# Low halves of two weight blocks, the context and the second tokens from VectorE to GpSimd, with the order of steps laid anew, in a decoder layer on eight cores

### What is the reference?

```python
# x, ctx_2048: (16, 256, 512)
# 1. differential self-attention, 16 heads, two 16-wide q/k per head
p1, p2 = softmax(q1 @ k1.T * 0.25), softmax(q2 @ k2.T * 0.25)
attn = p1 @ v - lambda_full * (p2 @ v)           # v: 32 wide
attn = attn * rsqrt(mean(attn**2) + 1e-5) * subln_weight * (1 - LAMBDA_INIT)
x = layernorm(x + attn @ Wo.T)
# 2. cross-attention over channels: batch x (256 channels, 512 long), 16 heads of 16, with biases
x = layernorm(x + (Wo2 @ (softmax(q2.T @ k2 * 0.25) @ v2) + bo))     # k2, v2 from ctx_2048
# 3. ternary feed-forward, 512 -> 2048 -> 512
scale = mean(|W|) + 1e-8;  Wq = clip(round(W / scale), -1, 1) * scale  # up, gate, down
x = layernorm(x + (silu(x @ up.T) * (x @ gate.T)) @ down.T)
```

### What does the change do?

The low halves of the self-attention output weights (`W:5`), the cross-attention weights (`W:6`), both batches' context (`CSL:0`, `CSL:1`) and the second batch's tokens (`XSL:1`) are computed on GpSimd. For the two weight blocks ScalarE first scales the f32 source in place with a second pass, and GpSimd then does a plain subtraction. `UGP` becomes two steps (up, gate) that other work can stand between; from its first block on, `S` has two PSUM banks and the other products two. The lists of all engines are laid anew. The work on TensorE is the same.

```diff
@@ ORDER_TEXT, "dve", the head of the list
-        W:0 XSL:0 W:1-3 QKL:0.0 W:4 BS QKL:0.1-3 W:5 CSL:0 A:0.1.0-7 A:0.1.12-14 VVL:0.0 T:0.1.0-1 A:0.1.8 XSL:1
-        VVL:0.1 W:6 A:0.1.15 A:0.1.9-11 A:0.1.16 T:0.1.2 A:0.1.17 QKL:1.0 A:0.1.18-24 T:0.1.3 A:0.1.25 QKL:1.1
+        W:0 XSL:0 W:1-2 QKL:0.0-1 W:3-4 QKL:0.2-3 A:0.1.0-7 A:0.1.12-13 BS T:0.1.0-1 A:0.1.14 A:0.1.8 VVL:0.0 A:0.1.15
+        A:0.1.9 VVL:0.1 LAM A:0.1.10-11 A:0.1.16 T:0.1.2 A:0.1.17-22 QKL:1.0 A:0.1.23-26 T:0.1.3 A:0.1.27-28 QKL:1.1
...
@@ "act", the head
-        W:0 XS:0 W:1-3 QK:0.0 W:4 QK:0.1-2 BS QK:0.3 W:5 CS:0 VV:0.0 XS:1 VV:0.1 W:6 S:0.1.0.0-1 S:0.1.1.0-1
-        S:0.1.2.0-1 QK:1.0 AVE:0.1.0 S:0.1.3.0-1 AVE:0.1.1 WA:0 S:0.1.4.0-1 S:0.1.5.0-1 AVE:0.1.2 S:0.1.6.0-1
+        W:0 XS:0 W:1-3 QK:0.0-1 W:4 CS:0 QK:0.2-3 BS VV:0.0-1 XS:1 W:5-6 S:0.1.0.0-1 S:0.1.1.0-1 S:0.1.2.0-1
+        S:0.1.3.0-1 S:0.1.4.0 QK:1.0 AVE:0.1.0 S:0.1.4.1 S:0.1.5.0-1 AVE:0.1.1 WA:0-1 AVE:0.1.2 S:0.1.6.0-1 S:0.1.7.0
...
@@ "pe", the head
-        QKP:0.0.0-1 QKP:0.1.0-1 QKP:0.2.0-1 BT QKP:0.3.0-1 VVP:0.0.0 VVP:0.1.0 VVP:0.0.1 A:0.1.0-7 A:0.1.12-14
-        VVP:0.1.1 T:0.1.0-1 A:0.1.8 A:0.1.15 A:0.1.9-10 S:0.1.0.0-1 S:0.1.1.0 QKP:1.0.0 S:0.1.1.1 S:0.1.2.0 QKP:1.0.1
+        QKP:0.0.0-1 QKP:0.1.0-1 QKP:0.2.0-1 QKP:0.3.0 BT QKP:0.3.1 VVP:0.0.0 VVP:0.1.0 VVP:0.0.1 VVP:0.1.1 A:0.1.0-7
+        A:0.1.12-13 QKP:1.0.0 T:0.1.0-1 A:0.1.14 A:0.1.8 A:0.1.15 A:0.1.9-11 QKP:1.0.1 S:0.1.0.0-1 S:0.1.1.0
...
@@ "pool", "sp", the heads
-        SUB:0.1.0-9 R1B:0.0 R1N:0.0 SUB:0.1.10 R1B:0.1 R1N:0.1 SUB:0.1.11-15 SUB:1.1.0-2 R1B:0.2 R1N:0.2 R1B:0.3
+        CSL:0 XSL:1 W:5-6 SUB:0.1.0-9 R1B:0.0 R1N:0.0 SUB:0.1.10-11 R1B:0.1 SUB:0.1.12 R1N:0.1 SUB:0.1.13-15
...
-        XT:0 LWO XC:0 OPS:0.1.0.1 OPS:0.1.0.0 LWX XT:1 OPS:0.1.1.1 OPS:0.1.1.0 T:0.1.0-1 WD:0 T:0.1.2 WD:1-2 T:0.1.3
-        WD:3 OPS:1.1.0.1 OPS:1.1.0.0 WD:4-5 T:0.1.4 WD:6-11 T:1.1.0 OPS:1.1.1.1 OPS:1.1.1.0 WD:12-15 T:1.1.1 LOADX:0
+        XT:0 XC:0 LWO OPS:0.1.0.1 OPS:0.1.0.0 XT:1 LWX OPS:0.1.1.1 OPS:0.1.1.0 T:0.1.0-1 LOADX:0 XC:1 T:0.1.2 WD:0-4
+        T:0.1.3 OPS:1.1.0.1 OPS:1.1.0.0 WD:5-7 T:0.1.4 WD:8-11 T:1.1.0 OPS:1.1.1.1 OPS:1.1.1.0 WD:12-17 T:1.1.1
...
@@ banks()
+    ffn, maxima_end = order.index(("UGP", 0, 0, 0)), order.index(RING_A[-1])
...
         if s[0] == "S":
-            of[s] = chunks.index(s) % S_BANKS
...
-        elif first < n < last:
-            of[s] = S_BANKS
...
+            ring = range(S_BANKS if n < ffn else S_BANKS - 1)
+        elif n < first or n > last:
+            ring = range(S_BANKS + 1 + A_BANKS * (n > last))
         else:
-            of[s] = free % (S_BANKS + 1 + A_BANKS * (n > last))
...
+            ring = range(S_BANKS - (n > ffn), S_BANKS + 1 + A_BANKS * (n > maxima_end))
@@ sync
                     if b > 0:
-                        sp.wait_ge(x_lo.sem, x_lo.at(("CSL", b - 1)))
+                        sp.wait_ge(x_lo_pool.sem, x_lo_pool.at(("CSL", b - 1)))
...
                     if i == 0:
-                        sp.wait_ge(w_lo.sem, w_lo.at(("W", W_X)))
+                        sp.wait_ge(w_lo_pool.sem, w_lo_pool.at(("W", W_X)))
@@ tensor
-                    b, e = s[1:]
...
+                    b, e, w = s[1:]
+                    if w == 0:
...
+                        take_wait(bank(s)[:, 0:1])
...
+                    if w == 1:
+                        last.then_inc(full.sem, 1)
@@ scalar
-                    act.activation(dst, src, ACT.Copy, scale=sub_s if i == W_O else W_UP).then_inc(w_hi.sem, 1)
+                    scale = sub_s if i == W_O else W_UP
+                    last = act.activation(dst, src, ACT.Copy, scale=scale)
+                    if i >= W_O:
+                        last = act.activation(src, src, ACT.Copy, scale=scale)
+                    last.then_inc(w_hi.sem, 1)
@@ gpsimd
+                elif kind == "W":
...
+                    pool.wait_ge(w_hi.sem, w_hi.at(s))
+                    pool.tensor_tensor(lo, src, hi, ALU.subtract).then_inc(w_lo_pool.sem, 1)
+                elif kind in ("XSL", "CSL"):
...
+                    pool.tensor_tensor(low[:, :], stage, high[:, :], ALU.subtract).then_inc(x_lo_pool.sem, 1)
```

More of the change, by code:

```diff
@@ L79 @@
[L79 to L83, removed]
@@ new lines @@
+        A:0.1.12-13 QKP:1.0.0 T:0.1.0-1 A:0.1.14 A:0.1.8 A:0.1.15 A:0.1.9-11 QKP:1.0.1 S:0.1.0.0-1 S:0.1.1.0
+        A:0.1.16-17 S:0.1.1.1 S:0.1.2.0 T:0.1.2 S:0.1.2.1 A:0.1.18 S:0.1.3.0-1 A:0.1.19-22 S:0.1.4.0-1 AV:0.1.0
+        A:0.1.23 S:0.1.5.0-1 A:0.1.24-25 AV:0.1.1 A:0.1.26 S:0.1.6.0-1 S:0.1.7.0 A:0.1.27 AV:0.1.2 T:0.1.3 A:0.1.28
+        QKP:1.1.0-1 S:0.1.7.1 A:0.1.29 AV:0.1.3 A:0.1.30-31 AV:0.1.4 QKP:1.2.0 S:0.1.8.0 AV:0.1.5 QKP:1.2.1 S:0.1.8.1
+        S:0.1.9.0 AV:0.1.6 A:1.1.0-1 S:0.1.9.1 S:0.1.10.0 A:1.1.2-3 AV:0.1.7 T:0.1.4 S:0.1.10.1 S:0.1.11.0-1 A:1.1.4
@@ new lines @@
+        QKP:1.3.0 AV:0.1.8 QKP:1.3.1 A:1.1.5-7 AV:0.1.9 S:0.1.12.0 A:1.1.8 S:0.1.12.1 S:0.1.13.0-1 T:1.1.0 S:0.1.14.0
+        AV:0.1.10 A:1.1.9-10 S:0.1.14.1 S:0.1.15.0 A:1.1.11 S:0.1.15.1 VVP:1.0.0-1 A:1.1.12 AV:0.1.11 A:1.1.13-15
+        ATP:0.0 S:1.1.0.0 AV:0.1.12 S:1.1.0.1 AV:0.1.13 A:1.1.16-17 VVP:1.1.0-1 A:1.1.18 AV:0.1.14 A:1.1.19
+        S:1.1.1.0-1 S:1.1.2.0 AV:0.1.15 S:1.1.2.1 A:1.1.20-21 S:1.1.3.0 K2P:0.0 A:1.1.22 AV:1.1.0 T:1.1.1 S:1.1.3.1
+        K2P:0.1 AV:1.1.1 A:1.1.23-24 S:1.1.4.0 AV:1.1.2 S:1.1.4.1 S:1.1.5.0 V2P:0.0 A:1.1.25 T:1.1.2 S:1.1.5.1
@@ new lines @@
+        S:1.1.6.0 ATP:0.1 A:1.1.26-28 AV:1.1.3 S:1.1.6.1 S:1.1.7.0 OPP:0.0 A:1.1.29-31 S:1.1.7.1 S:1.1.8.0 OPP:0.1
+        S:1.1.8.1 AV:1.1.4 S:1.1.9.0-1 AV:1.1.5 V2P:0.1 AV:1.1.6 Q2P:0.0 AV:1.1.7-8 T:1.1.3 Q2P:0.1 A:0.2.0-1
+        S:1.1.10.0 A:0.2.2 S:1.1.10.1 WSP S:1.1.11.0-1 A:0.2.3 S:1.1.12.0-1 S:1.1.13.0-1 A:0.2.4-5 S:1.1.14.0-1
+        S:1.1.15.0 A:0.2.6 AV:1.1.9 S:1.1.15.1 A:0.2.7-8 AV:1.1.10 A:0.2.9-10 ATP:1.0 A:0.2.11-12 AV:1.1.11
+        A:0.2.13-16 AV:1.1.12 T:0.2.0 A:0.2.17-21 AV:1.1.13 A:0.2.22 S:0.2.0.0-1 AV:1.1.14-15 S:0.2.1.0-1 S:0.2.2.0-1
@@ new lines @@
+        S:0.2.3.0 A:0.2.23-24 S:0.2.3.1 S:0.2.4.0-1 S:0.2.5.0-1 AV:0.2.1 A:0.2.25-27 ATP:1.1 A:0.2.28-30 S:0.2.6.0-1
+        A:0.2.31 OPP:1.0 A:0.2.32 T:0.2.1 A:0.2.33 S:0.2.7.0 OPP:1.1 S:0.2.7.1 S:0.2.8.0 A:0.2.34 AV:0.2.3 AV:0.2.5
+        AV:0.2.7 S:0.2.8.1 S:0.2.9.0-1 A:0.2.35-36 Q2P:1.0 A:0.2.37-38 S:0.2.10.0-1 S:0.2.11.0 A:0.2.39-40 AV:0.2.9
+        A:0.2.41 S:0.2.11.1 S:0.2.12.0-1 A:0.2.42-43 XTP:0.0 A:0.2.44 S:0.2.13.0-1 S:0.2.14.0 A:0.2.45 Q2P:1.1
+        A:0.2.46-48 AV:0.2.11 S:0.2.14.1 A:0.2.49-50 V2P:1.0 T:0.2.2 S:0.2.15.0-1 A:0.2.51-53 V2P:1.1 A:0.2.54-56
@@ new lines @@
+        S:0.2.16.0-1 S:0.2.17.0 A:0.2.57 K2P:1.0 A:0.2.58-60 S:0.2.17.1 S:0.2.18.0-1 AV:0.2.13 AV:0.2.15 A:0.2.61-63
+        S:0.2.19.0-1 S:0.2.20.0 K2P:1.1 S:0.2.20.1 S:0.2.21.0 T:0.2.3 S:0.2.21.1 A:1.2.0-1 AV:0.2.17 S:0.2.22.0-1
+        A:1.2.2 S:0.2.23.0 A:1.2.3-4 AV:0.2.19 A:1.2.5 S:0.2.23.1 S:0.2.24.0 A:1.2.6-7 S:0.2.24.1 A:1.2.8 AV:0.2.21
+        A:1.2.9 S:0.2.25.0-1 A:1.2.10-11 S:0.2.26.0 A:1.2.12 AV:0.2.23 A:1.2.13-15 S:0.2.26.1 S:0.2.27.0-1 XTP:0.1
+        A:1.2.16-17 S:0.2.28.0-1 A:1.2.18 AV:0.2.25 T:1.2.0 S:0.2.29.0 A:1.2.19 S:0.2.29.1 S:0.2.30.0 A:1.2.20-21
@@ new lines @@
+        AV:0.2.27 A:1.2.22-23 S:0.2.30.1 S:0.2.31.0 XTP:0.2 S:0.2.31.1 A:1.2.24-26 S:1.2.0.0-1 OTP:0.0 A:1.2.27
+        AV:0.2.29 AV:0.2.31 A:1.2.28 S:1.2.1.0-1 A:1.2.29-30 S:1.2.2.0-1 XTP:0.3 S:1.2.3.0 A:1.2.31-32 S:1.2.3.1
+        A:1.2.33 S:1.2.4.0-1 OTP:0.1 A:1.2.34 AV:1.2.1 S:1.2.5.0-1 A:1.2.35-37 OP2P:0.0 S:1.2.6.0-1 S:1.2.7.0
+        A:1.2.38-39 T:1.2.1 OP2P:0.1 A:1.2.40 AV:1.2.3 AV:1.2.5 S:1.2.7.1 A:1.2.41 S:1.2.8.0-1 FTP:0.0 A:1.2.42
+        S:1.2.9.0 A:1.2.43-44 S:1.2.9.1 S:1.2.10.0 AV:1.2.7 S:1.2.10.1 A:1.2.45 FTP:0.1 A:1.2.46 S:1.2.11.0-1 A:1.2.47
@@ new lines @@
+        S:1.2.12.0 A:1.2.48-49 S:1.2.12.1 S:1.2.13.0 UGP:0.0.0 T:1.2.2 UGP:0.0.1 S:1.2.13.1 UGP:0.1.0 A:1.2.50
+        UGP:0.1.1 UGP:0.2.0 A:1.2.51 S:1.2.14.0 UGP:0.2.1 S:1.2.14.1 UGP:0.3.0-1 AV:1.2.9 AV:1.2.11 AV:1.2.13 XTP:1.0
+        A:1.2.52-53 S:1.2.15.0 A:1.2.54 UGP:0.4.0-1 A:1.2.55-57 S:1.2.15.1 S:1.2.16.0 UGP:0.5.0 S:1.2.16.1 S:1.2.17.0
+        UGP:0.5.1 S:1.2.17.1 A:1.2.58-59 UGP:0.6.0 S:1.2.18.0-1 A:1.2.60 UGP:0.6.1 S:1.2.19.0 A:1.2.61-63 S:1.2.19.1
+        S:1.2.20.0 AV:1.2.15 S:1.2.20.1 UGP:0.7.0 S:1.2.21.0 UGP:0.7.1 T:1.2.3 S:1.2.21.1 S:1.2.22.0 AV:1.2.17
@@ new lines @@
+        AV:1.2.19 AV:1.2.21 S:1.2.22.1 S:1.2.23.0 UGP:0.8.0 S:1.2.23.1 S:1.2.24.0 UGP:0.8.1 S:1.2.24.1 UGP:0.9.0
+        S:1.2.25.0 UGP:0.9.1 S:1.2.25.1 UGP:0.10.0 S:1.2.26.0-1 UGP:0.10.1 UGP:0.11.0-1 S:1.2.27.0-1 AV:1.2.23
+        S:1.2.28.0-1 XTP:1.1 AV:1.2.25 S:1.2.29.0-1 UGP:0.12.0 S:1.2.30.0-1 UGP:0.12.1 S:1.2.31.0 UGP:0.13.0
+        S:1.2.31.1 AV:1.2.27 AV:1.2.29 AV:1.2.31 UGP:0.13.1 UGP:0.14.0-1 OTP:1.0 XTP:1.2-3 UGP:0.15.0-1 OTP:1.1
+        DN:0.0.0-2 OP2P:1.0-1 DN:0.0.3 DN:0.1.0-2 FTP:1.0-1 DN:0.1.3 UGP:1.0.0-1 UGP:1.1.0-1 UGP:1.2.0-1 UGP:1.3.0-1
@@ new lines @@
```

(126 more changed lines are left out.)

118 lines of the change are left out of this document (20 added, 98 removed).

### What did one profiled run look like?

One profiled execution on the slowest core, in us unless ns is written; L12 is line 12 of the kernel. 1 busy time (PEld: TensorE's weight loads), 2 busy tenths in 40 slices (PEclk: granted clock), 3 DMA queues, 4 the chain that ended last, 5 costly groups with the idle time before them and its releaser, 6 DMA issues.

```text
span 364.2 us, 6597 instructions; the slowest of 8 cores (356.5 to 364.2 us)
## 1 busy us (share of the span) xinstructions
PE 322.5 (89%) x2496; PEld 180.2 (49%) x2496; DVE 263.3 (72%) x493; ACT 248.1 (68%) x433; POOL 106.8 (29%) x78
## 2 busy tenths in 40 slices
...
GB/s 183 332 114 245 54 106 191 235 254 131 202 268 281 170 189 127 0 232 58 0 233 144 1 66 195 147 29 2 59 58 2 116 0 2 2 1 2 58 2 58
DMA packets 17905, 41.42 MB, mean 114 GB/s; under 512 B 2897, under 2 KB 9042, under 8 KB 17490
## 3 DMA queue, kind: packets, MB, share of 16 engines
...
## 4 chain that ended last, share of the span: by engine, by line
PE 58%; DVE 22%; DMA 7%; issue 5%; ACT 4%; POOL 1%; SPq 1%; POOLq 0%; ACTq 0%
PE ps_v L721 7%; PE ps_f L784 7%; PE ps_s L701 6%; PE ps_s L784 5%; DVE mcol L1153 5%; PE ps_f L583 5%; PE ps_a L676 5%; PE ps_s L583 4%; DMA area_act<-in_w_ffn 4%; DVE mcol L1150 4%; PE ps_a L784 3%; DMA hid<-in_xT 2%; PE ps_f L800 2%; PE ps_a L800 2%; PE ps_s L800 2%
## 5 line engine op out<-in xcount | busy, mean ns | idle before, releaser
L928 ACT ACTIVATE area_prob<-ps_s 128x512 f32<-128x512 f32 x192 | 104.1, 602 | 11.7 <-PE ps_s L701 6.9
L1153 DVE TENSOR_REDUCE mcol<-ps_a 128x1 f32<-128x512 f32 x128 | 80.6, 681 | 5.9 <-PE ps_a L676 5.5
L998 POOL TENSOR_TENSOR area_prob<-area_prob 128x1024 f16<-128x1024 f32 x32 | 62.6, 1976 | 42.3 <-ACT area_prob L928 42.1
L1019 POOL TENSOR_TENSOR rstd<-var,small 128x1 f32<-128x1 f32 x8 | 4.9, 608 | 146.2 <-DVE var L1051 146.2
L676 PE MATMUL ps_a<-area_ops 127*128 127x512 f16 x128 | 41.9, 388 | 5.3 <-DVE mcol L1153 5.1
L1150 DVE TENSOR_REDUCE mcol<-ps_a 128x2 f32<-128x512 f32 x64 | 40.3, 680 | 6.1 <-PE ps_a L671 5.9
L701 PE MATMUL ps_s<-area_ops 128*128 128x512 f16 x128 | 40.6, 381 | 0.3 <-ACT area_prob L928 0.3
L855 ACT ACTIVATE area_act<-area_act,small 128x1024 f32<-128x1024 f32 x24 | 27.4, 1155 | 2.3 <-DMA area_act<-in_w_ffn 2.3
L671 PE MATMUL ps_a<-area_ops 127*128 127x256 f16 x128 | 23.0, 289 | 5.3 <-DVE mcol L1150 4.4
L844 ACT ACTIVATE area_act<-area_act 128x1024 f32<-128x1024 f32 x24 | 25.4, 1063 | 3.1 <-DMA area_act<-in_w_ffn 3.0
L862 ACT ACTIVATE w<-area_act,round_col 128x1024 fp8e4<-128x1024 f32 x24 | 27.0, 1154 | 0.0
...
## 6 DMA issues: line engine op xcount, KB each, us to landing
...
hid<-in_ctx_in SPq DMA_DIRECT2D x2, 512.0 KB, 11.0
```

Source lines behind the costliest of these rows:

```text
L928: act.activation(prob32[t % N32][:, half * BANK:(half + 1) * BANK], bank(s), ACT.Exp, scale=SCALE)\
L998: pool.tensor_tensor(prob_lo[t % NPL], prob32[t % N32], prob_hi[t % N32], ALU.subtract)\
L1153: dve.tensor_reduce(mcol[:, g, n:n + 1], bank_a(s), AX.X, ALU.max).then_inc(a_free.sem, 1)
```

### How long did it take before?

| | |
|---|---|
| median of 3 runs | 366.81 us |
| profiled execution | 366.27 us |
| span of its slowest core (cores 356.5 to 364.2) | 364.2 us |
| TensorE busy | 322.5 us (89%) |
| VectorE busy | 263.3 us (72%) |
| ScalarE busy | 248.1 us (68%) |
| GpSimd busy | 106.8 us (29%) |
| chain that ended last | TensorE 58%, VectorE 22%, DMA 7%, issue 5%, ScalarE 4%, GpSimd 1% |

### Did it help?

New time over old: 0.9889, so faster.

The kernel after takes 363.02 us (median of 4 runs, 362.44 to 363.61) against 366.90 us before (4 runs, 366.66 to 368.02): a ratio of 0.9889, 95% interval 0.9862 to 0.9915, or 3.9 us less. The cores' spans in the profiled executions average 357.75 us against 360.5 us before. Some executions of some kernels ran slow, with one die at a lower granted clock; all ratios and all medians of the experiments leave them out. A ratio is taken against the kernel before as it was timed beside that run and need not be exactly the quotient of the two medians.

The account below looks back on a forecast made before the run. VectorE was taken to set the pace early, TensorE to be full from about 210 us. About 8 us leave VectorE, 2 to 3 are given back, 1 to 2 lost on TensorE: 366.8 - 4 = 362.8 us, between 358 and 367.5.

Parts of the forecast that it names:

- the moved value projections: At the head, value products put ahead of the first scores: 1 to 2 us lost in TensorE's own work.
- What is won must be won earlier: Before about 210 us, where VectorE sets the pace: 28.80 us of 30 busy from 60 to 90 us.
- 30.00 us busy of 30: TensorE from 270 to 300 us: no idle time worth the name from about 210 us to the last product.
- No wait for the second bank to remove: From about 210 us: TensorE is full, so split up-gate blocks and their second bank have no wait to remove.
- a missed third score bank: Feed-forward stage: part of the case of about 369 us, with first exponentials and quantising 6 us late.
- adverse case: GpSimd's 8 us of weights delay first value products and weight stream: about 369 us; chance of slower 0.18.
- 6.9 us off VectorE at the head, of which some 4 remain: Four low halves leave VectorE ahead of some 45 us, about 8 us in all; some 4 us gain remain.
- What the second passes and GpSimd's subtractions give back: At the head: ScalarE about 4 us more, GpSimd 4.2 us per weight block; 2 to 3 us given back.

### Why the time was right, and its main step wrong

The forecast was 362.8 us, and 363.02 us was measured. The sum behind it was: about 8 us leave VectorE at the head, about 4 us are given back by ScalarE's second pass, GpSimd's slower subtractions and the moved value projections, and behind 210 us nothing can be won as TensorE is full there. The amount came out; its place did not. That a net of 4 us forecast for the head agrees with the 3.2 us (3.9 us in the metric) gained behind it is luck.

**"What is won must be won earlier": wrong, and this is the main cause of the result.** When 150 of 289.4 us of matmul work are issued, the new kernel is at 207.5 us and the old one at 207.1, no difference within the spread of the cores. From there to the last matmul it needs 144.4 us instead of 147.6. The step that failed was to read "30.00 us busy of 30" as full use. Each change between full-width matmuls and the four-column-tile matmuls of the cross-attention's value products costs 0.09 us going in and 0.14 us coming out, and the profile counts this as busy. The new order has these 32 products in 21 runs instead of 32. With them taken apart again into 32 runs, and nothing else changed, the stretch took 147.1 us, and the kernel 365.05 us against 366.49 us of the kernel before beside it (0.9967, where the change has 0.9889). So the joined runs are what most of the measured gain rests on, between 1.9 and 2.7 of the 3.2 us: 8 of the 11 joints lie in that stretch and account for 8 x 0.23 = 1.9 us directly, and 2.7 us go when they are taken apart.

**"No wait for the second bank to remove": half right.** Matmuls into an up-gate block after scores, maxima or other blocks started about 0.6 us late in total before and hardly at all after, too little in each case for the list of waits to show. But the bank isn't a gain of its own: in the old order the new banks alone took 374.37 us against 365.87 us (1.0246), with 6.7 us of waiting for exponentials on the slowest core from 225 to 300 us. The prediction named a missed third score bank as part of its adverse case; the new order avoided it.

**"6.9 us off VectorE at the head, of which some 4 remain": a net that isn't there.** Moved alone, in the old order, the five low halves made the kernel slower, 369.41 us against 366.49 us (1.0077): the first subtraction of probabilities began at 49.78 us instead of 44.13 on the slowest cores. The adverse case of the prediction had this step, GpSimd's weights holding up the first value products; its missed score bank did not come. The new order with the low halves on VectorE took 366.9 us against 365.87 us (1.0036) and was 5.0 us behind the change at 150 us of work. So the two parts need each other: each one alone leaves the head at 212 to 212.5 us, both together at 207.5, against 207.1 before. The relief is worth 5.0 us inside the new order, which itself costs about the same at the head; up to an estimated 2 us of it can be TensorE's clock, which up to 207 us was at its lower level for 13.7 us with the order alone and for 9.4 us with the change, and the places that the low halves had on VectorE's list may not be the best. The prediction took the relief for a gain over the old kernel and gave the new order no price there.

**What the second passes and GpSimd's subtractions give back: durations right, path wrong.** The second passes took 1.99 and 1.89 us (about 4 us forecast), GpSimd's subtractions 4.07 and 4.24 us (4.2 us forecast). Yet on the slowest core ScalarE was through with them at 40.8 us and GpSimd with its own at 45.5 us, and the first exponential started at 48.4 us, when its scores were done. Neither stood directly ahead of it. What GpSimd's subtractions did hold up is the next term.

**A term that was missing: VectorE held by GpSimd.** While GpSimd subtracted, VectorE's subtraction of 256 elements took 3.4 to 4.3 us on four cores, 0.42 us before. On the other four the product of the lambda vectors, 128 x 32, took 2.7 to 4.1 us, under 0.2 us before, and ScalarE's exponentials stood behind it: they started 2.0 to 3.6 us after their scores were done. With the move alone a subtraction of 128 x 1 took 3.85 us on all eight cores. With the bias step put ahead of the maxima, the hold fell on the lambda product on all eight cores, and the kernel took 361.17 us (0.9852), with an interval that overlaps that of the change. So the hold is shown, and what it costs the kernel is not. The Trainium skill, "GPSIMD Engine Reference", section Specifications, says that GpSimd's SBUF interfaces are shared with VectorE, with contention for VectorE's instructions with two SBUF inputs; the held steps are of that kind, and the row maxima, which read PSUM, went on at 0.68 us each.

What stays open: the rest of the 3.2 us behind the joints, of which the 0.6 us of late starts into up-gate blocks may be a part, as no run took the second bank or the divided blocks out of the new order; and how the order's cost at the head splits between the held VectorE steps, TensorE's clock and the exponentials that come 3 us later. Nor did a run price the moved value projections (1 to 2 us forecast) by themselves. It was also not tried to keep the old head with the new order behind it, or to place GpSimd's long subtractions clear of all of VectorE's two-operand steps.
